# Regrouping the float32r products of a TensorE step and redrawing both ends of a four-layer graph network

### Which function is being tuned?

```python
x = layernorm(x + L0(x, adj))     # relu(concat(x, adj @ x / degree) @ W^T)
x = layernorm(x + L1(x, adj))     # two hypergraph convolutions, relu and layer norm between, + x
x = layernorm(x + L2(x, adj))     # (adj @ (x @ W + b)) / row sums
x = layernorm(x + L3(x, adj))     # attention: masked softmax over axis 1, elu(att @ (x @ W))
```

### What was edited?

No operation is changed. The lists of stages of TensorE, ScalarE, VectorE and GpSimd are put in another order, with other lags for the latter three. In TensorE's step the float32r products of layer 3 move from between conv2_aggregate and l2_aggregate to between conv1_product and conv2_product, so that all float32r products of a step stand together. The 18 idle products of keep_warm go. fill() and drain() are rewritten on all four engines, and the loops start or end one step elsewhere. Of TensorE, in the order of the diff:

```diff
             def step(s):
+                stage(adjacency, s, 0)
                 stage(l3_aggregate, s, 7)
-                stage(adjacency, s, 0)
                 stage(l0_aggregate, s, 2)
                 stage(conv2_aggregate, s, 4)
-                stage(l3_product, s, 7)
                 stage(l2_aggregate, s, 5)
                 stage(l3_sources, s, 6)
                 stage(conv1_product, s, 3)
+                stage(l3_product, s, 7)
                 stage(conv2_product, s, 4)
                 stage(l2_product, s, 5)
                 stage(l0_project, s, 1)
                 stage(conv1_aggregate, s, 2)
             def fill():
-                keep_warm(11)
                 l0_project(0)
-                keep_warm(7)
                 first_degree_rows(0)
                 w1_column_sums()
+                adjacency(0)
                 l0_aggregate(0)
-                adjacency(0)
                 adjacency(1)
+                adjacency(2)
                 l0_project(1)
+                adjacency(3)
                 first_degree_rows(1)
-                adjacency(2)
                 l0_aggregate(1)
-                adjacency(3)
                 conv1_aggregate(0)
...
             fill()
-            for s in range(11, 63):
+            for s in range(12, 63):
                 step(s)
             drain()
```

More of the change, by code:

```diff
@@ L634, in fill @@
+                adjacency(10, -9)
                 l0_project(7)
-                conv1_product(5)
-                l3_aggregate(1)
-                l2_aggregate(3)
+                conv2_product(4)
+                l3_sources(2, 8)
+                l2_aggregate(3, 3)
                 l0_aggregate(7)
-                adjacency(9, -8)
-                conv2_product(4)
+                adjacency(11, -9)
+                conv1_product(6)
+                l2_product(3)
+                conv2_aggregate(5)
@@ L641, in fill @@
+                l2_aggregate(4)
+                l3_aggregate(2)
                 l3_product(1)
[L642 to L645, removed]
+                conv2_product(5)
+                conv1_aggregate(7)
+                l2_product(4)
+                l3_sources(3, 8)
                 l0_project(8)
-                conv1_product(6)
-                l3_aggregate(2)
-                l2_aggregate(4)
+                conv1_product(7)
@@ L660, in fill @@
+                conv1_aggregate(8)
+                l0_aggregate(9)
+                conv2_aggregate(7)
                 l3_product(3)
[L661 to L666, removed]
+                l3_aggregate(4)
+                l3_sources(5)
+                conv1_product(8)
+                l2_aggregate(6)
+                conv2_product(7)
@@ L667, in drain @@
+                conv1_aggregate(9)
+                l2_product(6)
+                l3_product(4)
+                l0_project(10)
             def drain():
+                adjacency(63)
+                conv2_aggregate(59)
+                l0_aggregate(61)
+                l2_aggregate(58)
                 l3_aggregate(56)
-                adjacency(63)
-                l0_aggregate(61)
-                conv2_aggregate(59)
                 conv1_product(60)
-                l2_aggregate(58)
                 l3_product(56)
@@ L899, in fill @@
                 round_xt(2)
+                keep_adj(0)
                 edge_weights(4)
-                keep_adj(0)
+                keep_adj(1)
                 round_w1()
[L903 to L906, removed]
                 variance(0, "l0")
                 keep_adj(2)
+                keep_pb(1)
+                scale_w2()
                 keep_adj(3)
                 round_z(0)
+                round_xt(3)
                 variance(1, "l0")
                 keep_pb(2)
+                round_z(1)
+                relu_u(0)
+                keep_adj(4)
+                keep_adj(5)
                 round_w2()
[L914 to L918, removed]
                 variance(0, "l1a")
                 keep_adj(6)
-                round_sh(0)
+                round_xt(4)
+                keep_adj(7)
                 relu_u(1)
                 variance(2, "l0")
+                variance(1, "l1a")
+                round_sh(0)
+                keep_pb(3)
                 round_xt(5)
-                variance(1, "l1a")
-                keep_pb(3)
-                keep_adj(7)
+                round_z(2)
+                variance(3, "l0")
                 edge_weights(8)
-                round_z(2)
+                round_z(3)
                 round_wl()
@@ L957, in fill @@
-                round_sh(3)
-                round_ax3(0)
                 round_ax(2)
                 relu_u(4)
+                round_sh(3)
+                scale_x3(1)
+                keep_pb(6)
+                variance(4, "l1a")
+                round_ax3(0)
+                round_z(5)
+                round_xt(8)
+                variance(6, "l0")
+                leaky(1)
+                variance(3, "l1b")
+                exp_att(1)
                 keep_adj(8)
-                scale_x3(1)
@@ L963, in fill @@
-                variance(4, "l1a")
                 exp_elu(0)
[L965 to L969, removed]
-                round_sh(4)
+                round_ax3(1)
+                keep_adj(9)
+                relu_u(5)
+                round_sh(4)
+                variance(5, "l1a")
+                keep_adj(10)
+                round_z(6)
+                keep_pb(7)
+                round_xt(9)
@@ L971, in fill @@
+                scale_x3(2)
+                edge_weights(12)
+                leaky(2)
                 variance(0, "l3")
-                round_xt(9)
-                keep_pb(7)
+                round_ax(3)
+                keep_adj(11)
+                variance(4, "l1b")
+                variance(7, "l0")
                 shift_l3(0)
+                exp_att(2)
                 norm_l3(0)
[L976 to L979, removed]
@@ L980, in fill @@
-                variance(5, "l1a")
-                keep_adj(9)
-                exp_elu(1)
[L983 to L987, removed]
+                round_sh(5)
+                round_ax(4)
+                relu_u(6)
+                round_ax3(2)
+                exp_elu(1)
+                variance(6, "l1a")
+                round_z(7)
+                variance(5, "l1b")
+                leaky(3)
@@ L988, in fill @@
+                exp_att(3)
+                keep_pb(8)
+                round_xt(10)
+                scale_x3(3)
+                round_ax3(3)
+                relu_u(7)
+                round_ax(5)
+                variance(7, "l1a")
+                variance(8, "l0")
+                exp_elu(2)
+                round_sh(6)
+                leaky(4)
                 variance(1, "l3")
-                exp_att(2)
-                round_xt(10)
-                keep_pb(8)
+                scale_x3(4)
@@ new lines, in fill @@
+                variance(9, "l0")
+                exp_elu(3)
+                round_ax3(4)
+                shift_l3(2)
+                leaky(5)
+                norm_l3(2)
+                exp_att(5)
+                scale_x3(5)
+                round_ax(6)
+                relu_u(8)
+                variance(3, "l3")
+                variance(8, "l1a")
+                round_z(9)
+                shift_l3(3)
+                variance(7, "l1b")
+                exp_elu(4)
+                keep_pb(10)
@@ L1035, in drain @@
                 exp_att(57)
+                round_z(61)
+                variance(59, "l1b")
+                shift_l3(55)
+                scale_x3(57)
+                keep_pb(62)
+                norm_l3(54)
+                round_sh(60)
+                norm_l3(55)
                 variance(56, "l3")
-                round_z(61)
-                norm_l3(55)
-                keep_pb(62)
+                round_ax3(57)
+                leaky(58)
+                round_ax(59)
                 shift_l3(56)
-                norm_l3(56)
@@ L1042, in drain @@
[L1042 to L1052 removed]
+                exp_att(58)
+                variance(62, "l0")
+                relu_u(61)
+                exp_elu(57)
+                variance(61, "l1a")
@@ L1053, in drain @@
+                scale_x3(58)
+                norm_l3(56)
+                round_z(62)
+                variance(60, "l1b")
                 keep_pb(63)
+                round_sh(61)
                 variance(57, "l3")
+                round_ax(60)
+                round_ax3(58)
+                leaky(59)
                 shift_l3(57)
-                variance(60, "l1b")
-                round_z(62)
+                scale_x3(59)
+                exp_att(59)
+                variance(63, "l0")
                 norm_l3(57)
-                round_ax3(58)
@@ L1122, in _ @@
             fill()
-            for s in range(12, 64):
+            for s in range(12, 63):
                 step(s)
@@ L1578, in fill @@
+                split_w1()
+                l0_residual(1)
                 first_an(1)
```

(235 more changed lines are left out.)

670 lines of the change are left out of this document (258 added, 412 removed).

### What did one profiled run look like?

How to read it: one execution, slowest core, us unless ns; L and a number is a source line. 1 busy time by engine, 2 the same in 40 slices (tenths; PEclk the granted TensorE clock), 3 DMA queues, 4 the chain that set the end, 5 groups by cost and what they waited for, 6 DMA issues and landing times.

```text
span 599.0 us, 16601 instructions
## 1 busy us (share of the span) xinstructions
PE 575.1 (96%) x3964; PEld 524.0 (87%) x3964; DVE 557.5 (93%) x2321; ACT 489.2 (82%) x1563; POOL 469.7 (78%) x828
## 2 busy tenths in 40 slices
PE   7789999999999999999999999999999999999983
PEld 6578888999999999999999999999999999998872
DVE  4999899999999999999999999999999999999983
ACT  3656878888888888888888888888888888889774
POOL 3459758888898888888888888888888888887641
PEclk9999999999999999999999999999999999999985
DMA  8612111231203122120312213121311311000010
GB/s 307 242 71 55 41 50 37 73 89 71 91 1 124 38 72 90 72 90 11 115 36 79 83 72 89 41 86 37 115 47 72 90 69 57 36 3 36 2 45 26
DMA packets 18814, 42.83 MB, mean 72 GB/s; under 512 B 4000, under 2 KB 5152, under 8 KB 18720
## 3 DMA queue, kind: packets, MB, share of 16 engines
q1 hardware_dynamic: 18432, 41.46, 20.5%
q10 hardware_dynamic: 288, 0.33, 0.3%
HBM read 33.36 MB, written 8.42 MB: 70 GB/s over the span
## 4 chain that ended last, share of the span: by engine, by line
PE 77%; POOL 8%; issue 7%; DVE 5%; ACT 2%; DMA 1%; DVEq 0%; POOLq 0%; SPq 0%; ACTq 0%
PE bank_l L471 8%; PE bank_l L472 8%; PE bank_l L474 8%; PE bank_conv L471 8%; PE bank_conv L472 8%; PE bank_conv L474 8%; PE bank_sh L494 8%; PE bank_agg L494 8%; PE bank_l L494 4%; PE bank_l L489 4%; PE bank_adj L464 2%; POOL rstd_l L1931 2%; PE bank_adj L545 1%; POOL rstd_l1a L1931 1%; POOL an_l1b L1936 1%
## 5 line engine op out<-in xcount | busy, mean ns | idle before, releaser
L1931 POOL TENSOR_TENSOR rstd_l<-var_eps_l,minus_half 128x1 f32<-128x1 f32 x192 | 116.0, 604 | 34.8 <-ACT squares_l L853 33.9
L853 ACT ACTIVATE squares_l<-y,shift_l 128x256 f32<-128x256 f32 x128 | 64.8, 506 | 18.8 <-DVE shift_l L1150 17.9
L471 PE MATMUL bank_l<-wl_hi,ax_hi 128*128 128x256 f32 x256 | 72.1, 305 | 2.0 <-DVE ax_lo L1436 1.6
L494 PEld LDWEIGHTS bank_sh<-s_l1a,h 128*128 128x128 f32 x512 | 66.4, 191 | 7.4 <-POOL s_l1a L1936 4.4
L494 PE MATMUL bank_sh<-s_l1a,h 128*128 128x128 f32 x512 | 68.0, 276 | 3.0 <-POOL s_l1a L1936 3.0
L1931 POOL TENSOR_TENSOR rstd_l1a<-var_eps_l1a,minus_half 128x1 f32<-128x1 f32 x64 | 41.9, 655 | 32.7 <-ACT squares_l1a L853 29.8
L472 PE MATMUL bank_l<-wl_lo,ax_hi 128*128 128x256 f32 x256 | 66.5, 283 | 0.0
L471 PE MATMUL bank_conv<-w_hi,sh_hi 128*128 128x256 f32 x256 | 62.9, 282 | 0.0
L472 PE MATMUL bank_conv<-w_lo,sh_hi 128*128 128x256 f32 x256 | 61.6, 277 | 0.0
L805 ACT ACTIVATE sh_hi<-bank_sh 128x512 fp32r<-128x512 f32 x64 | 38.3, 598 | 26.7 <-PE bank_sh L494 26.6
L1936 POOL TENSOR_SCALAR s_l<-adj_sb,rstd_l 128x128 f32<-128x128 f32 x64 | 55.3, 864 | 5.7
(11 more groups left out here) (142 smaller groups left out, 2129.2 us busy)
## 6 DMA issues: line engine op xcount, KB each, us to landing
xt_in<-in_x_feats SPq DMA_DIRECT2D x15, 512.0 KB, 3.7
x_in<-in_x_nodes SPq DMA_DIRECT2D x15, 512.0 KB, 4.7
out_x<-out_st SPq DMA_DIRECT2D x15, 512.0 KB, 4.8
a_in<-in_adj_rows SPq DMA_DIRECT2D x16, 256.0 KB, 2.7
at_in<-in_adj_cols SPq DMA_DIRECT2D x16, 256.0 KB, 3.0
deg_row<-degrees_dram SPq DMA_DIRECT2D x14, 256.0 KB, 3.9
w<-in_w_t SPq DMA_DIRECT2D x1, 512.0 KB, 5.8
w_g<-in_w_t SPq DMA_DIRECT2D x1, 512.0 KB, 7.6
```

The lines of the kernel that those rows point to most:

```text
L471: pe.matmul(psum, hi[c], w_hi[:, c], start=(c == 0), stop=False)
L494: mm = pe.matmul(chunk(psum, c), chunk(stationary, c), moving, start=True, stop=True)
L853: act.activation(squares[n][:, r], Y[n][:, r], ACT.Square, scale=WIDTH[n] ** -0.5, bias=shift[n][:, r:r + 1], accum_out=var_eps[n][:, r:r ...
L1931: pool.tensor_tensor(rstd[n][:, r:r + 1], var_eps[n][:, r:r + 1], minus_half[:], ALU.pow).then_inc(rstd_ready[n], 1)
```

### How fast was the old version?

| what | value |
|---|---|
| time, median of 3 runs | 602.29 us (600.68 to 602.35) |
| the profiled execution's own time | 600.75 us |
| its span in the profile | 599.0 us |
| TensorE (PE) busy | 575.1 us, 96% |
| VectorE (DVE) busy | 557.5 us, 93% |
| ScalarE (ACT) busy | 489.2 us, 82% |
| GpSimd (POOL) busy | 469.7 us, 78% |
| mean granted TensorE clock | 0.987 |

### What did the forecast say?

The prediction took TensorE to bound the kernel between the ends. From 602.3 us, 4.6 us saved over some 55 steps and zero, give or take 2 us, for both ends gave 597.7 us, between 594.0 and 602.0.

### Did it help?

The edit cost 1.4% of the run time.

The changed kernel takes 610.01 us (median of 4 runs, 609.16 to 611.03) against 601.6 us for the kernel before in the same comparison: 1.0144 times the time, with an interval of 1.0121 to 1.0167. The profiled execution spans 607.3 us, 8.3 us more than before.

A forecast was written before the change was run, and what follows sets the result against it.

The forecast's parts named there:

- What bounds the kernel: Between the ends: TensorE, busy 100.00 of 100 us, sets the step; VectorE needs about 8.3 us and could follow 8.49 us.
- The gain: TensorE's step: removing layer 3's entry into a float32r run saves 0.083 us, times some 55 steps 4.6 us.
- The way to the other side: VectorE's new order waits more for ScalarE: 0.08 us a step, 4.4 us over 55 steps, 606.7 us; slower had chance 0.09.
- Idle products and ends: Start and tail: first real products may run at a lower clock, perhaps hidden by DMA; both ends zero, give or take 2 us.

### Why was the prediction wrong?

The main cause: the redrawn VectorE order starts operations that read two SBUF tensors just ahead of the seven GpSimd operations that close a step, and these grow from 3.64 to 4.08 us a step in all. TensorE then waits for the last of them, wh, before it can transpose it (l3_sources), and a step takes 8.84 instead of 8.62 us. With five of those VectorE operations (base, x_b, y of layer 3 and the two dot products of wh_y) replaced by about equally long ones that read a single SBUF tensor, so that their results are left out, and all else in the same order, the changed kernel fell from 610.0 to 599.6 us.

Two steps of the forecast failed: it took TensorE for the only bound, with GpSimd's part of the loop at no cost, and it counted a saving on TensorE that doesn't exist.

- *What bounds the kernel.* The forecast took TensorE, busy 100.00 of 100 us, as the bound of every step, and asked only whether VectorE could follow. This step put the time outside the range: without GpSimd's delay the changed kernel takes 599.6 us, inside it. TensorE was the bound before, but by little: the loop from one l3_sources through VectorE, ScalarE and GpSimd to the next had 0.3 to 0.4 us to spare in three steps of four, and about none in the fourth. A full engine doesn't tell how near the next bound is. The slack of the wh that l3_sources waits for, which the trace of before has, does.
- *The gain.* The forecast read the longer first product of a float32r run, 0.083 us, as the price of entering the run, and counted 4.6 us for saving one a step. The time belongs to the float32 products ahead: conv2_aggregate takes 0.81 us until a float32r product starts and 0.89 us until another float32 one does. With it, conv2_aggregate and layer 3's product take 1.60 us in either order. With the two-input VectorE operations replaced in both kernels they take 599.67 (old order) and 599.63 us (new order). The regrouping by itself saves nothing that shows; in the traces of these two kernels the new order's step is 0.05 us longer, for a reason that stays open.
- *The way to the other side.* The forecast named it as VectorE waiting for ScalarE, at 0.08 us a step and 606.7 us. The sign came out so, and the loss was twice as large, but the mechanism was another: with VectorE's load and order kept and only the two-input operations replaced the loss was gone, so the 0.22 us a step came from GpSimd. It had a chance of 0.09, far too low for a change that moved nearly every stage of four engines whose loop was almost closed.
- *ScalarE's new wait.* Layer 3's product, now behind conv1's, makes ScalarE's exponential of its result (exp_elu) wait, and the relu of layer 1 behind it (relu_u, which makes h) starts 0.14 us later on average. This looked like a cause. But in the changed kernel with the two-input operations replaced relu_u starts as late as without, 2.74 and 2.75 us behind l3_sources, and the loss is gone. Putting relu_u ahead of exp_elu gave 612.2 us, 2 us more.
- *Idle products and ends.* This part held. Without the idle products the first real ones start 0.43 us apart instead of 0.23, and the first adjacency product still comes at 13.45 us instead of 13.30. That a lower clock made them slower, as the forecast supposed, no row shows: the granted clock of the first 20 us is 1.00 in both. The two ends together gained 1.3 us, within the 2 us that were allowed.

What stays open is how the loss splits among the five VectorE operations. x_b alone, moved 0.7 us later, brought 2.5 us back and met another GpSimd operation in one step of four.

### What carries over to other kernels?

When stages are reordered on engines that are nearly full, look for the loop that closes a step and for its slack, not only for the busiest engine: here TensorE was busy 100% and the loop through GpSimd had at most 0.4 us of 8.6 to spare. See which VectorE operations run beside the GpSimd operations of that loop, and put those with two SBUF inputs where GpSimd is off the path, or so that they start behind the GpSimd operation. A first product that looks long is tested by adding the stages on both sides of the boundary in either order, before a saving is counted.

### What did the runs show of the hardware?

A GpSimd operation that does almost no work is delayed as much as a large one by a VectorE operation with two SBUF inputs beside it: the 128x1 sum var_eps_l went from 0.19 to 0.41 us and the 128x1 power from 0.56 to 0.84 us, the 128x128 scaling an_l1b from 0.61 to 0.80. The same scaling beside a VectorE reduction with one SBUF input took 0.61 us. The delay goes by how much of the VectorE operation is left when the GpSimd operation starts: 0.27 us with 0.40 us left, 0.05 with 0.20, none with 0.12, and the power took 0.56 us in nine of ten steps in which the VectorE operation started just behind it.

A float32 product's last 0.08 us shows up in the record of whatever follows it on TensorE: as a longer first float32r product (0.36 us, where the next takes 0.28), or as a later start of the next float32 stage (0.89 us behind the start of conv2_aggregate instead of 0.81).
